# The product with the reciprocal of the softmax sum, moved from VectorE to GpSimd

**Profile.** How to read it: one execution, slowest core, us unless ns; L and a number is a source line. 1 busy time by engine, 2 the same in 40 slices (tenths; PEclk the granted TensorE clock), 3 DMA queues, 4 the chain that set the end, 5 groups by cost and what they waited for, 6 DMA issues and landing times.

```text
span 194.7 us, 5541 instructions
## 1 busy us (share of the span) xinstructions
PE 179.9 (92%) x2202; PEld 148.6 (76%) x2202; DVE 145.3 (75%) x410; ACT 76.7 (39%) x242; POOL 48.9 (25%) x67
## 2 busy tenths in 40 slices
PE   7899959979999999999999999989899898998995
PEld 2689859669998986777777776968788786887863
DVE  7799999761046289998998998786969768685570
ACT  2882041410001223543643553545454554545541
POOL 8029937000212031533531241211111211110000
PEclk9999996995599999999999999999999999999999
DMA  5999300000000000000000000000000000000001
GB/s 201 360 417 434 143 0 0 3 0 0 0 5 0 0 3 0 0 5 3 0 5 3 2 3 3 0 3 0 5 22 24 0 24 0 24 4 21 20 5 44
DMA packets 3484, 8.70 MB, mean 45 GB/s; under 512 B 641, under 2 KB 1666, under 8 KB 3330
## 3 DMA queue, kind: packets, MB, share of 16 engines
q1 hardware_dynamic: 3314, 7.95, 10.7%
q10 hardware_dynamic: 144, 0.39, 0.6%
HBM read 7.56 MB, written 0.79 MB: 43 GB/s over the span
## 4 chain that ended last, share of the span: by engine, by line
PE 62%; DVE 27%; issue 5%; ACT 2%; DMA 2%; DVEq 0%
PE pso L928 7%; PE bank L1237 7%; PE ppt L928 6%; PE ppt L1187 3%; DVE wg L582 3%; PE bank L1139 3%; DVE xl L605 3%; PE bank L1084 3%; PE bank L1089 2%; PE bank L1085 2%; PE bank L979 2%; PE bank L1078 2%; DMA win<-in_tokw 2%; PE bank L1010 2%; PE bank L1135 2%
## 5 line engine op out<-in xcount | busy, mean ns | idle before, releaser
L319 POOL TENSOR_TENSOR mv<-mv,cn 128x1 f32<-128x1 f32 x16 | 8.8, 550 | 61.5 <-DVE mv L675 61.5
L928 PE MATMUL pso<-xh,ws 128*128 128x240 f32 (+1 forms) x72 | 18.4, 375 | 2.8 <-DVE ws L597 2.0
L928 PEld LDWEIGHTS pso<-xh,ws 128*128 128x128 f32 x72 | 14.4, 242 | 4.6 <-issue 4.6
L476 ACT ACTIVATE pT<-ppt 128x444 f32<-128x444 f32 x15 | 8.3, 553 | 24.0 <-PE ppt L1187 15.7
L928 PE MATMUL ppt<-xh,ws 128*128 128x240 f32 (+1 forms) x72 | 16.5, 340 | 0.0
L1237 PE MATMUL bank<-lws,oT 128*128 128x192 f32 (+1 forms) x64 | 16.3, 353 | 0.1
L1197 PE MATMUL ppt<-pT,vs 64*32 64x64 f32 x768 | 14.1, 221 | 2.2 <-ACT pT L476 2.1
L1197 PEld LDWEIGHTS ppt<-pT,vs 64*32 64x32 f32 x768 | 11.5, 105 | 4.4 <-ACT pT L476 3.5
L1187 PE MATMUL ppt<-cn,pr 128*128 128x128 f32 x90 | 14.4, 282 | 0.0
L1237 PEld LDWEIGHTS bank<-lws,oT 128*128 128x128 f32 (+1 forms) x64 | 10.0, 187 | 3.9 <-issue 3.6
L469 ACT ACTIVATE pr<-pr 128x444 f32<-128x444 f32 x15 | 8.8, 586 | 10.5 <-DVE pr L738 10.5
(11 more groups left out here) (203 smaller groups left out, 483.3 us busy)
## 6 DMA issues: line engine op xcount, KB each, us to landing
lws<-in_lw SPq DMA_DIRECT2D x1, 2124.0 KB, 14.8
xin<-in_x SPq DMA_DIRECT2D x6, 336.0 KB, 6.7
win<-in_tokw SPq DMA_DIRECT2D x3, 576.0 KB, 8.2
win<-in_tokw SPq DMA_DIRECT2D x2, 384.0 KB, 8.3
out<-hid SPq DMA_DIRECT2D x8, 96.0 KB, 1.6
win<-in_tokw ACTq DMA_DIRECT2D x1, 384.0 KB, 3.5
cn<-in_con SPq DMA_DIRECT2D x1, 326.0 KB, 8.5
gb<-in_tokgb SPq DMA_DIRECT2D x1, 30.0 KB, 3.1
```

The source lines that it names most:

```text
L319: nc.gpsimd.tensor_tensor(mv[:, u % 2, 3:4], mv[:, u % 2, 2:3], cn[:, C_HALF:C_HALF + 1], ALU.pow).then_inc(token_rstd, 1)
L476: nc.scalar.activation(pT[:].rearrange("p (y b) s q -> p y (b s) q", y=2)[:, :, :, 0:SEQ], ppt[:, :, 0:3 * P].rearrange("p y (g q) -> p y ...
L928: mm = pe.matmul(patches(bank[2 * ih + b0], a), ws[:, c, k, part * P:(part + 1) * P], moving(v[:, c], a, half, ih), start=opens, stop=clos ...
```

**Timings so far.**

| | before |
|---|---|
| time, median of 3 runs | 194.03 us (194.03 to 195.48) |
| span of the profiled execution | 194.7 us |
| busy: TensorE matmuls | 179.9 us (92%) |
| busy: VectorE | 145.3 us (75%) |
| busy: ScalarE | 76.7 us (39%) |
| busy: GpSimd | 48.9 us (25%) |
| chain that ended last | TensorE 62%, VectorE 27%, issue 5%, ScalarE 2%, DMA 2% |

**Computes.**

```python
scores = einsum('bhqd,bhkd->bhqk', q, k) / sqrt(16)
attn = softmax(scores, axis=-1)      # exp(s - max) / sum(exp(s - max))
out = einsum('bhqk,bhkd->bhqd', attn, v)
h = h + out @ wo.T
```

**Patch.** For units 0 to 14 VectorE ends its part with the reciprocal. GpSimd then multiplies the 128x444 exponentials by it, in place, as the last thing in its loop step, and it now sets `probs_ready`. VectorE waits for GpSimd's previous product before it writes the single reciprocal buffer again. The softmax of unit 15 is unchanged.

```diff
-        probs_ready = sem("probs_ready")
+        reciprocals_ready = sem("reciprocals_ready")
...
+        probs_ready = sem("probs_ready")
...
+            def scale_probs(u):
+
+                pool.wait_ge(reciprocals_ready, u + 1)
+                e = pr[:, u % 2, :, :, 0:SEQ].rearrange("p g i k -> p (g i) k")
+                nc.gpsimd.tensor_tensor(e, e, rec[:, 1, :].unsqueeze(2).to_broadcast([P, HEADS, SEQ]),
+                                        ALU.mult).then_inc(probs_ready, 1)
+
             def w2_rest(k):
...
                 if TILES <= u + 1 < UNITS:
                     add_bias(u + 1)
+                if u >= 1:
+                    scale_probs(u - 1)
...
                 after(m)
-                m = mark(nc.vector.reciprocal(rec[:, 1, :], rec[:, 0, :]))
-                after(m)
-                nc.vector.tensor_tensor(e, e, rec[:, 1, :].unsqueeze(2).to_broadcast([P, HEADS, SEQ]),
-                                        ALU.mult).then_inc(probs_ready, 1)
+                if u >= 1:
+
+                    dve.wait_ge(probs_ready, u)
+                nc.vector.reciprocal(rec[:, 1, :], rec[:, 0, :]).then_inc(reciprocals_ready, 1)
```

**Outcome.** Slower: a run takes 0.74% more time than it did.

| | before | after |
|---|---|---|
| time, median of 20 runs each | 196.07 us (193.65 to 197.91) | 196.47 us (194.12 to 197.49) |
| ratio, first comparison | 1 | 1.0074 [1.0038, 1.0110] |
| ratio, second comparison (12 runs after, 35 before) | 1 | 0.9986 [0.9942, 1.0030] |
| span of the profiled execution | 194.7 us | 194.2 us |
| VectorE busy | 145.3 us | 136.0 us |

The changed kernel is within 1% of the kernel before. The two comparisons disagree by more than the effect. The last line of the table removes that scatter: it leaves out the embedding at the start, where no instruction of the change runs, and there the change costs 0.35 us, or 0.35 / 194 = 0.18%.

What follows compares the result with a forecast made beforehand. The prediction took a loop through TensorE and VectorE, without the product, to bound the repeating units. Losses of about +0.6 us, less a little VectorE gains elsewhere, gave +0.4 us and a time of 194.4 us, range 193.5 to 196.0.

Steps and rivals of the forecast that it cites:

- VectorE's 9.3 us: Units 0 to 14: the product takes about 0.62 us per unit from VectorE, outside the binding loop; almost none should show.
- The margins in the repeating units: Repeating units: GpSimd's product ends before the transposes of the probabilities, with 0.3 us to spare in layer one, 0.4 in layer two.
- GpSimd's product, 1.13 us: Each moved product: 444 elements on GpSimd take about 1.13 us, plus some 0.1 us of hand-over.
- The feared 1.7 us: Rival: GpSimd's product takes 1.7 us, delaying transposes in some 13 units and at both edges, for about 198.5 us.
- The two edges: Where layer one ends, transposes start 0.4 us later; in the first attending unit a loss of 0.2 us is likely.
- 0.2 that VectorE gains elsewhere: Place not named: a little that VectorE gains, lowering the sum from about +0.6 us to +0.4 us.
- the final +0.4 us: Whole kernel: net slowdown, about +0.6 us of losses less a little that VectorE gains elsewhere.

**Why the prediction was right in its mechanism and wrong in its range.**

**What moved the time.** The change costs 0.35 us of about 194. All of it arises at two of the 15 products, those of units 0 and 5. In the first attending step and in the last step of layer one, TensorE reaches the transposes of the probabilities before GpSimd has finished. They start 0.25 and 0.23 us later than with the product on VectorE. Of that the kernel keeps 0.10 and 0.23 us, plus 0.02 us in between, no more than two executions of one kernel differ by. With these two products put back on VectorE, the part from the first maximum to the last residual took 122.73 us, against 122.70 before and 123.05 with the change. With only these two on GpSimd it took 123.08 us.

**VectorE's 9.3 us did not show: right.** The prediction said that the product is outside the loop of the repeating units, which runs through TensorE's matmuls and VectorE's rotary products, norm and router. VectorE's busy time fell from 145.3 to 136.0 us, and it waited instead, in layer one for TensorE's projection and embedding (0.23 and 0.46 us in one unit) and in layer two for the rounded tokens (1.91 us, 1.22 before). Leaving the product out altogether made the attention part only 0.12 us shorter.

**The margins in the repeating units: right, a little small.** The prediction gave the transposes 0.3 us to spare in layer one and 0.4 us in layer two; they had 0.53 and 0.63 us. The mis-sized term is GpSimd's product, 1.13 us interpolated from two other operations, 0.945 us measured. The feared 1.7 us did not come. One unit of the 13, the first transposed in layer two, had no time to spare: its transposes waited for GpSimd and started 0.11 us later, which the prediction did not foresee, but TensorE's next step, the router, began 0.36 us late like all that follows the last step of layer one, and no later.

**The two edges: right place, too large.** The prediction said 0.4 us where layer one ends and 0.2 us in the first attending step, 0.6 in all, less 0.2 that VectorE gains elsewhere. Measured were 0.23 and 0.10 us. Where layer one ends, the shorter product accounts for it: 1.13 - 0.945 = 0.185 us. In the first step the loss is smaller than the transposes' delay of 0.25 us, because in the kernel before TensorE's query-key product ended there at 77.67 us and VectorE's shift of the scores only at 78.02; VectorE, now earlier, made room for a part of the delay. No further gain elsewhere was found. That the final +0.4 us came near the measured 0.35 us is luck: the losses were put too large and the gain was put too large, and the two errors cancelled.

**The time, 194.4 us in 193.5 to 196.0: wrong.** The step that failed is the base. The prediction added its 0.4 us to 194.03 us, the median of three runs, although one of those three took 195.48 us and the profiled execution had a span of 194.7 us; runs of both kernels took about 1.8 us more than their span, so that execution was one of about 196.5 us. Over 20 runs the same kernel before had a median of 196.07 us. Its runs fall near 194, 195.6 or 197 us, and two of the first three fell into the fastest group. This 196.07 us alone lies above the range, which ended at 196.0 us; the changed kernel's 196.47 us lies outside for this reason, and not for the change. Within 1% was the forecast as the likeliest case, and both ratios lie within it, the first with an interval that reaches 1.011.

**The ratio of 1.0074 is larger than the cost.** The cost of 0.35 us is 1.0018. The rest did not repeat: a second comparison gave 0.9986 [0.9942, 1.0030], and the medians of all runs give 1.0020 and 1.0015. The first ratio is high for two reasons of the sample. Four runs near 196.9 us count in it after and none of that group before; and 2 of 20 runs after but 6 of 20 before were near 194 us, while in the second comparison it was 3 of 12 and 5 of 35. Within each group the changed kernel was 0.23 to 0.30 us slower (194.30 against 194.00, 195.81 against 195.58, 197.15 against 196.88; medians over both comparisons).

The groups go with TensorE's clock. Of the runs whose granted clock is on record, over all versions of the kernel, 15 of 16 near 194 us had a mean of 0.982, and 86 of 88 longer ones 0.965 to 0.974. In seven traces the first maximum came between 68.17 and 70.03 us, and two executions of the same kernel before differed there by 0.95 us, with a granted clock of 0.57 and 0.72 in the stretch from 42 to 54 us. No run held the clock fixed and no trace shows either kernel in a run near 194 us, so that the clock makes the groups is argued and not shown. What decides how long the clock stays low in one execution stays open.

**What to carry to other kernels.**

Before moving work to an idle engine, find what stands right behind it on the engine that waits: here 12 of 15 places had 0.5 us or more to spare, one had none and yet cost nothing, and the two at the edges of the pipeline, where a neighbouring stage is missing, made the whole difference. A wait that shows in the profile is not yet a cost: at one of the three places where TensorE waited for GpSimd, the kernel lost nothing. Freeing a busy engine brings nothing where each of its stretches is started by another engine; the busy share does not tell, the waits that take the freed time do. Where runs scatter by more than the effect, compare traces from a common instant behind the scatter, and take the base of a forecast from the spread of the runs, not from a median of three.

**What the runs showed of the hardware.**

- GpSimd's two-input product over 128x444 in float32, one input a broadcast of 12 values, took 945 ns (939 to 947 over all traces); that is 1.52 times VectorE's 622 ns. 1.13 us had been interpolated from a 192-element addition (602 ns) and a 576-element subtraction (1409 ns).
- The hand-over was short: 0.08 us from the end of VectorE's reciprocal (74.08) to GpSimd's start (74.16), and 0.05 us from GpSimd's end (75.10) to the transposes (75.15).
- VectorE's residual addition, with one input in PSUM, took 0.35 us beside GpSimd's product and 0.35 us without it. "SBUF — State Buffer" of the Trainium skill (Who interferes with whom) says that a VectorE instruction contends with GpSimd in a two-port mode or with two inputs in SBUF, and not with one; the trace agrees for one SBUF input, and no run here shows the other case.
- The same program spent between 68.63 and 69.58 us up to its first maximum in two executions, with TensorE's clock at its lower level for a different share of the stretch from 42 to 54 us (mean granted clock 0.72 and 0.57). Five of the seven traces show an earlier slow stretch as well (0.50 from 30 to 32 us in the first trace of before); in two, one of them of the changed kernel, the clock stayed full there. From 54 us on the clock was full in every trace, and the 122.7 us behind the first maximum repeated to 0.02 us.
